# A fused attention and routed-expert kernel: three rotating bank pairs for scores and maxima, and a new order of the step

## The chip, the cores and the metric

The kernel runs on one core of a Trainium2 chip. The metric is the device time of one execution in microseconds. Its engines work side by side, each through a queue of its own in program order, and are held together by semaphores: TensorE (PE; its weight loads are listed as PEld), VectorE (DVE), ScalarE (ACT), GpSimd (POOL), and SyncE (SP), which only issues transfers. PSUM is the memory that TensorE writes: eight banks of 512 fp32 numbers in each of 128 partitions.

## The reference

The input `x` has 16 samples of 256 tokens with 128 channels. Three things are added:

```
xn  = layernorm(x)
out = x + attention(xn) + ffn(xn)

attention: Q, K, V = relu(xn @ W + b)           16 heads of 8 channels
           S = Q K^T / sqrt(8), masked by key and causally
           P = softmax(S) * query_mask
           layernorm(P V + xn) * gamma + beta
ffn:       h = rmsnorm(xn) * rms_weight
           top 2 of 8 experts by softmax(h @ gate_w^T), their weights normalised
           xn + sum over the 2 of  w * ((silu(h w1^T) * (h w3^T)) w2^T)      inner width 448
```

## The kernel before

The preamble loads `x`, normalises it (VectorE bound, until about 120 us) and turns it into `XNT` with the channels in partitions. Then follow the attention steps, one for each sample, and behind them 39 tiles of 256 token rows, gathered by expert, through the feed-forward part (`tile`), and an end that adds it all up.

**Exact scores in bf16.** Queries and keys are fp32. Each is split into three bf16 parts, written to DRAM (`scr_parts`, L342) and read back so that the products of the parts stand as 48 rows of one contraction per head (`q_ops`, `k_ops`, L325), with rows behind them for the key mask (L319), for the causal block and for the row's maximum (L332). `q_ops` and `k_ops` hold 16 heads in two halves of the partitions, so that two matmuls, `j` = 0 and 1, use different rows of the array.

**Two passes over the scores.** `max_unit` (L1057, L1069) makes scores with the queries in partitions, and VectorE's `reduce` takes the row maximum from them (L789). There are six maximum units per sample (`UNITS`), two with eight heads by 128 queries and keys, four with four heads by 256 keys. They all use one pair of banks, `MAX_BANKS`, so each waits for the reduction of the one before (`maxima_ready`). The maxima are turned (`turn_maxima`, L1160), copied by ScalarE (L601, L602), split in two on GpSimd (`part_max`, L453) and sent into the rows of `q_ops` (L332), so that the second pass gives scores less their maximum. `exp_scores` is this second pass, with the keys in partitions: four groups of four heads, each an early part (`EARLY`, keys 0 to 127 by all queries, two banks) and a late part (`LATE`, keys 128 to 255 by queries 128 to 255, half of two banks). ScalarE takes the exponential of each part (L581, L583). `weigh` (L1105, L1109) multiplies the result with the values, which carry a column of ones for the denominator, into `OUT`; ScalarE copies it to `out_t` (L591), `turn` (L1123) turns it, and VectorE's `attended` divides (L796 to L813). `mask_diagonals` adds the causal mask to a block with four small matmuls.

**The step.** Step `t` works on several samples at once: it projects sample `t + 4` (`project`, L1145, L1146; copies on ScalarE L613, L614; `split` on GpSimd L460 to L464; parts to DRAM L342), reads the operands of `t + 3` (L319, L325) and the tokens of `t + 2` (L312), takes the maxima of `t + 2`, projects the values of `t + 1` and turns its maxima, makes scores, exponentials and outputs of `t`, and divides the outputs of `t - 1`. The steps run from -4 to 15, those from 3 to 10 as a loop of two turns by four steps. The order in each engine's queue is written out by hand in `do`. On TensorE it is: score group 0, maxima 0, turn of maxima, group 1, maxima 1, weigh 0, project, group 2, maxima 2, weigh 1, values, group 3, maxima 3, weigh 2, turn, maxima 4, weigh 3, maxima 5. On VectorE: reductions 0 to 2, values, reduction 3, `attended`, reductions 4 and 5; the routing (`logits`, `choose`, `rank`, `place`, `tile_experts`) is put between them in steps -1 to 2. On GpSimd: `part_max`, `split`, five row scatters into the experts' slots (L487, from step 3 on, 64 in all). The tile stage reads slots, so SP waits for all scatters before its first tile load.

Of the kernel before, what the change touches and what calls it, by code (L numbers as in the profile page):

```python
# [27 lines left out]
MROW = FROW + 2  # L28
ROWS = MROW + 2
# [49 lines left out]
def build(nc, x, wq, bq, wk, bk, wv, bv, gamma, beta, rms_w, gate_wt, w13, w2t, out):  # L79
    with ExitStack() as ctx:  # L80
# [59 lines left out]
        exp_early = [sb(f"p0_{i}", [P, 4, T]) for i in range(2)]  # L140
        exp_late = [sb(f"p1_{i}", [P, 4, P]) for i in range(2)]
        quo += [p[:].rearrange("p a t -> p (a t)").rearrange("p (t c) -> p t c", c=C) for p in exp_early]
# [29 lines left out]
        silu = [p[:].rearrange("p (a b) t -> p a (b t)", b=2) for p in exp_late]  # L172
        gated_t = exp_early
# [12 lines left out]
        TILE_IN = LATE[:, 1, 0:ST]  # L186
        TURNED_TILE = LATE[:, 0, :].rearrange("p (h c) -> p h c", c=32)
        ROUTED = LATE[:, 0, 0:NT * E_].rearrange("p (t e) -> p t e", e=E_)
# [17 lines left out]
        early_scores_ready, late_scores_ready, max_scores_ready, weighed, outputs_turned = sem("early_scores_ready"), sem("late_scores_ready"), sem("max_scores_ready"), sem("weighed"), sem("outputs_turned")  # L206
        maxima_copied, qk_copied, early_exp_ready, late_exp_ready, outputs_copied = sem("maxima_copied"), sem("qk_copied"), sem("early_exp_ready"), sem("late_exp_ready"), sem("outputs_copied")
# [19 lines left out]
        GATE_BANKS, UP_BANKS = [EARLY[:, 0:2, :], EARLY[:, 2:4, :]], [MAX_BANKS[:, i, :].rearrange("p (c t) -> p c t", c=2) for i in range(2)]  # L227
# [3 lines left out]
        N_AUG = 16 * 2 * 3  # L231
        N_TOP = 16 * 2 * 2
        N_WRITTEN = 16 * 6
        UNITS = 6
# [38 lines left out]
        def _(sp):  # L273
# [29 lines left out]
            def do(at, has, t):  # L303
# [9 lines left out]
                if has(3):  # L313
                    w = at(3)
                    if not w.first4:
                        sp.wait_ge(late_scores_ready, w.before(4, 4, n=4))
# [334 lines left out]
        def _(dve):  # L651
# [226 lines left out]
            def do(at, has, t):  # L878
# [35 lines left out]
                if t == 2:  # L914
                    place(1)
# [412 lines left out]
```

## Time and profile before

| | |
|---|---|
| median of three runs | 702.22 us (695.72 to 703.25) |
| profiled execution | 699.19 us |
| its span | 697.0 us, mean granted TensorE clock 0.907 |
| TensorE busy | 476.0 us, 68% of the span |
| VectorE busy | 478.5 us, 69% |
| ScalarE busy | 244.4 us, 35% |
| GpSimd busy | 276.4 us, 40% |
| bytes moved | 85.22 MB, 122 GB/s on average |

All durations below come from the profiled execution. A line of the timeline view reads: start, duration of the group of like instructions, engine, line of the kernel, operation, output and input, count; in brackets how long the engine had been idle and what ended that. Matmul durations overlap, so distances between starts tell what a group costs. The granted clock is given as a share: 1.00 is 2.4 GHz, 0.50 is 1.2 GHz.

### The profile page before, as it was taken

How to read it: one execution, taken by the hardware profiler on the slowest of the kernel's cores; microseconds unless marked ns; L12 is line 12 of the kernel's file. 1: busy time of each engine (PE TensorE's matmuls, PEld its weight loads, DVE VectorE, ACT ScalarE, POOL GpSimd, SP SyncE). 2: the span in 40 equal slices, each digit the busy share in tenths (PEclk: the TensorE clock that was granted, in tenths of full speed). 3: DMA queues.
4: the chain of work that ended last, by engine and by line, in shares of the span. 5: the costliest groups of instructions: out<-in, count | busy, mean ns of one | idle time of the engine just before them, and what ended most of it. 6: DMA issues, size and time to landing. Idle time of an engine off the chain costs nothing.

```text
span 697.0 us, 13395 instructions
## 1 busy us (share of the span) xinstructions
PE 476.0 (68%) x4297; PEld 338.7 (49%) x4297; DVE 478.5 (69%) x967; ACT 244.4 (35%) x514; POOL 276.4 (40%) x319
## 2 busy tenths in 40 slices
PE   0001076366887788688887777989899899899930
PEld 0000075144554455455554545767667667767720
DVE  5999998357576655365556623688888888888515
ACT  0046433023454544454444571222222222222200
POOL 7126771033322644254555350433433443344330
PEclk9999999998778988798888998999999999999985
DMA  5008999845333554355455013555464554554539
GB/s 144 9 0 98 138 66 51 196 100 113 80 63 93 143 123 124 92 120 120 119 126 142 22 53 127 168 170 164 137 167 148 145 166 145 157 154 150 160 104 292
DMA packets 105087, 85.22 MB, mean 122 GB/s; under 512 B 18733, under 2 KB 91762, under 8 KB 105042
## 3 DMA queue, kind: packets, MB, share of 16 engines
q1 hardware_dynamic: 100498, 75.22, 48.5%
q0 software_dynamic: 4544, 9.38, 4.1%
q8 instruction: 31, 0.51, 0.3%
q14 instruction: 14, 0.11, 0.1%
HBM read 52.65 MB, written 29.33 MB: 118 GB/s over the span
## 4 chain that ended last, share of the span: by engine, by line
PE 36%; DVE 33%; issue 11%; DMA 6%; POOL 5%; SPq 4%; ACT 3%; DVEq 2%; POOLq 0%; ACTq 0%
DVE row_max L789 7%; PE EARLY L1236 5%; PE MAX_BANKS L1069 4%; PE OUT L1105 4%; PE MAX_BANKS L1242 3%; PE OUT L1278 3%; PE MAX_BANKS L1057 3%; DVE XN L752 3%; PE EARLY L1081 2%; PE MISC L1145 2%; POOL y_tok L513 2%; DMA tmp<-in_w 2%; SPq L342 2%; DVE tmp L667 2%; PE OUT L1109 1%
## 5 line engine op out<-in xcount | busy, mean ns | idle before, releaser
L789 DVE TENSOR_REDUCE row_max<-MAX_BANKS 128x4 f32<-128x1024 f32 (+1 forms) x96 | 117.5, 1224 | 103.2 <-PE MAX_BANKS L1057 102.1
L1236 PE MATMUL EARLY<-tmp 128*128 128x256 f32 x312 | 87.4, 404 | 23.2 <-DVE tmp L1004 15.1
L1069 PE MATMUL MAX_BANKS<-k_ops,q_ops 51*128 51x256 bf16 (+1 forms) x512 | 47.0, 297 | 64.1 <-DVE row_max L789 55.3
L581 ACT ACTIVATE p<-EARLY 128x1024 f32<-128x1024 f32 x64 | 66.3, 1036 | 54.7 <-PE EARLY L1057 47.3
L513 POOL DMA_INDIRECT y_tok<-values,aux x78 | 76.4, 979 | 17.7 <-issue 15.4
L1278 PE MATMUL OUT<-p,tmp 128*128 128x256 f32 (+1 forms) x312 | 81.4, 392 | 0.0
L1236 PEld LDWEIGHTS EARLY<-tmp 128*128 128x128 f32 x312 | 55.0, 196 | 42.2 <-issue 30.5
L487 POOL DMA_INDIRECT slots<-tmp,slot x64 | 62.4, 975 | 17.9 <-issue 17.3
L1040 PE MATMUL EARLY<-ident,XN 128*128 128x128 f32 x32 | 7.8, 424 | 89.0 <-DVE XN L754 70.4
L1242 PE MATMUL MAX_BANKS<-tmp 128*128 128x256 f32 x234 | 66.5, 395 | 0.0
L511 POOL TENSOR_TENSOR tick<-zero 128x1 f32<-128x1 f32 x39 | 7.4, 190 | 146.6 <-DVE values L997 146.6
L1278 PEld LDWEIGHTS OUT<-p,tmp 128*128 128x128 f32 (+1 forms) x312 | 53.0, 189 | 17.0 <-issue 12.9
L1069 PEld LDWEIGHTS MAX_BANKS<-k_ops,q_ops 51*128 51x128 bf16 x512 | 20.6, 112 | 78.6 <-DVE row_max L789 61.3
L460 POOL TENSOR_TENSOR rest<-qk_full,part 128x512 f32<-128x512 f32 x16 | 20.0, 1249 | 81.8 <-ACT qk_full L614 81.8
L1242 PEld LDWEIGHTS MAX_BANKS<-tmp 128*128 128x128 f32 x234 | 46.8, 200 | 7.1
L1040 PEld LDWEIGHTS EARLY<-ident,XN 128*128 128x128 f32 x32 | 6.5, 228 | 89.4 <-issue 86.1
L981 DVE TENSOR_TENSOR p<-p,MAX_BANKS 128x512 f32<-128x512 f32 x39 | 26.8, 688 | 28.1 <-PE MAX_BANKS L1242 14.0
L1105 PE MATMUL OUT<-p,values 128*32 128x256 f32 x512 | 45.7, 433 | 0.0
L633 ACT ACTIVATE p<-EARLY 128x512 f32<-128x512 f32 x39 | 23.3, 598 | 60.1 <-PE EARLY L1236 60.1
L453 POOL TENSOR_TENSOR mpart<-mfull,mpart 16x256 bf16<-16x256 f32 x16 | 10.6, 659 | 84.8 <-ACT mfull L602 84.8
L643 ACT COPY out_t<-OUT 128x256 f32<-128x256 f32 x39 | 14.5, 372 | 70.0 <-PE OUT L1278 70.0
L1057 PE MATMUL MAX_BANKS<-mq,diag 64*128 64x128 bf16 (+1 forms) x384 | 38.8, 288 | 0.0
(208 smaller groups left out, 1010.1 us busy)
## 6 DMA issues: line engine op xcount, KB each, us to landing
tmp<-in_w SPq DMA_DIRECT2D x39, 448.0 KB, 3.6
tmp<-in_w2t SPq DMA_DIRECT2D x39, 256.0 KB, 2.7
scr_parts<-part SPq DMA_DIRECT2D x32, 192.0 KB
q_ops<-scr_parts SPq DMA_DIRECT2D x32, 192.0 KB
k_ops<-scr_parts SPq DMA_DIRECT2D x32, 192.0 KB
slots<-out_t SPq DMA_DIRECT2D x1, 5070.0 KB, 41.0
tmp<-slots SPq DMA_DIRECT2D x39, 130.0 KB, 2.7
scr_parts<-part SPq DMA_DIRECT2D x32, 128.0 KB
```

The lines of the kernel that those rows point to most:

```text
L487: nc.gpsimd.indirect_dma_start(out=slots, out_offset=bass.IndirectOffsetOnAxis(ap=slot[i][:, t:t + 1], axis=0), in_=slot_rows[:, t, :], in ...
L513: nc.gpsimd.indirect_dma_start(out=y_tok, out_offset=bass.IndirectOffsetOnAxis(ap=aux[w.r][:, s, 0:1].bitcast(I32), axis=0), in_=result[w. ...
L581: nc.scalar.activation(exp_early[g % 2][:], EARLY[:], ACT.Exp, scale=SCALE).then_inc(early_exp_ready, 1)
L633: nc.scalar.activation(silu[0], GATE_BANKS[0], ACT.Silu).then_inc(silu_ready, 1)
L789: nc.vector.reduce_max(top_of, MAX_BANKS[:].rearrange("p j (h k) -> p j h k", h=n), AXX).then_inc(maxima_ready, 1)
L981: TT(u[:, 0:2, :], silu[0], UP_BANKS[0], ALU.mult).then_inc(gated_ready, 1)
L1057: last = mm(diagonals[j][:, :, first:first + QB], diag[rows, one:one + P], moving[rows, 0:n, QB * j:QB * j + QB], start=False, stop=first ...
L1069: mm(banks[j][:, i, :], q[j][0:MROW, first + i, q0:q0 + P], k[j][0:MROW, first + i, 0:width], start=(i == 0), stop=False, skip_group_check ...
L1105: mm(o[32 * i:32 * i + 32, :], va[:, 0, 4 * g + i, :], exp_early[g % 2][:, i, :], start=(g % 2 == 0), stop=False, skip_group_check=True)
L1236: last = mm(GATE_BANKS[h][:, q, :], wt[:, 2 * h + q, :], tile_t[w.par], start=(q == 0), stop=True, skip_group_check=True)
L1242: last = mm(UP_BANKS[h][:, q, :], wt[:, 4 + 2 * h + q, :], tile_t[w.par], start=(q == 0), stop=True, skip_group_check=True)
L1278: last = mm(OUT[:, 0, :], w2_s[w.par][k, q, :], gated_t[w.par][k, q, :], start=(q == 0), stop=(q == 3))
```

## The change

- The six banks of `EARLY`, `LATE` and `MAX_BANKS` become three pairs, `SCORES[0..2]`. A score group of four heads becomes two units of two heads (X0 to X7), each a bank pair with the early and the late part side by side, 384 columns in a bank. Maximum units M0 to M5 use the same pairs, by a written table (`SCORE_BANKS`); `TAKEN_BY` says whose reader must be done before a pair is written again, and `banks_free` waits for it.
- One exponential per score unit, 768 elements, into `exps`; `weigh` reads both parts from there and waits once.
- TensorE's order becomes: X0, X1, M0, turn of maxima, X2, M1, weigh 0, X3, M2, X4, project, M3, X5, M4, weigh 1, X6, values, X7, M5, weigh 2, turn, weigh 3. VectorE's: five reductions, values, the sixth reduction, `attended`, and in step 1 both `rank` parts behind it. ScalarE's follows the units.
- The key mask's two transfers become one, and the four for the maximum rows two, each with a row in either half of the partitions.
- `ROUTED` moves to the output bank, with new waits ahead of the first sample's M0, M2 and first weighing.
- `silu`, `gated_t` and two scratch tiles lie in `exps`.

```diff
+XW = T + P
...
+        exps = [sb(f"exps{i}", [P, 2, 2, XW]) for i in range(2)]
...
-        EARLY = ctx.enter_context(nc.psum_tensor("EARLY", [P, 4, T], F32))
-        LATE = ctx.enter_context(nc.psum_tensor("LATE", [P, 2, 512], F32))
-        MAX_BANKS = ctx.enter_context(nc.psum_tensor("MAX_BANKS", [P, 2, 512], F32))
+        SCORES = [ctx.enter_context(nc.psum_tensor(f"SCORES{i}", [P, 2, 512], F32)) for i in range(3)]
+        EARLY = SCORES[0][:].rearrange("p j (i t) -> p (j i) t", t=T)
+        TILE_IN = SCORES[2][:, 1, 0:ST]
+        TURNED_TILE = SCORES[2][:, 0, :].rearrange("p (h c) -> p h c", c=32)
+        ROUTED = OUT[:, 0, :].rearrange("p (t e) -> p t e", e=E_)
...
+        SCORE_BANKS = {"X0": 0, "X1": 1, "M0": 2, "X2": 0, "M1": 1, "X3": 2, "M2": 0,
+                       "X4": 1, "M3": 2, "X5": 0, "M4": 1, "X6": 2, "X7": 0, "M5": 1}
+        TAKEN_BY = {"X0": (("X", 7, -1), ("M", 2, -1)), "X1": (("M", 5, -1), ("X", 4, -1)), "X2": (("X", 0, 0),),
+                    "X3": (("M", 0, 0), ("X", 6, -1)), "X4": (("M", 1, 0), ("X", 1, 0)), "X5": (("M", 2, 0), ("X", 2, 0)),
+                    "X6": (("M", 3, 0), ("X", 3, 0)), "X7": (("X", 5, 0),),
+                    "M0": (("X", 6, -1), ("M", 3, -1)), "M1": (("X", 1, 0), ("M", 5, -1)), "M2": (("X", 2, 0), ("M", 2, -1)),
+                    "M3": (("X", 3, 0), ("M", 0, 0)), "M4": (("X", 4, 0), ("M", 1, 0)), "M5": (("M", 4, 0),)}
...
-                    for j in range(2):
-                        sp.dma_start(k_ops[w.r][j][KROW:KROW + 1, :, :],
-                                     mine.unsqueeze(1).broadcast_to([1, NH, T])).then_inc(operands_in[w.r], 16)
+                    sp.dma_start(k_full[w.r][KROW:KROW + 65:64, :, :],
+                                 mine.unsqueeze(1).broadcast_to([2, NH, T])).then_inc(operands_in[w.r], 16)
...
-                    for j in range(2):
-                        for r in range(2):
-                            sp.dma_start(q_ops[w.r][j][MROW + r:MROW + r + 1, :, :],
-                                         mpart[NH * j:NH * j + NH, r, :]).then_inc(max_parts_in[w.par], 16)
+                    for r in range(2):
+                        sp.dma_start(q_full[w.r][MROW + r:MROW + r + 65:64, :, :],
+                                     mpart[:, r, :]).then_inc(max_parts_in[w.par], 16)
...
+                def exp_of(w, x):
+
+                    act.wait_ge(scores_ready, w.all(GROUPS, x + 1))
+                    if x % 2 == 0 and not (w.zero and x < 4):
+                        act.wait_ge(weighed, w.all(4, x // 2 - 1))
+                    nc.scalar.activation(exps[x // 2 % 2][:, x % 2], SCORES[SCORE_BANKS[f"X{x}"]][:, :, 0:XW],
+                                         ACT.Exp, scale=SCALE).then_inc(exp_ready, 1)
...
                 top(2)
-                if has(1):
-                    values_of(at(1))
                 if t in (0, 2):
                     (choose if t == 0 else place)(0)
                 top(3)
-                if has(-1):
-                    attended(at(-1))
...
+                top(4)
+                if has(1):
+                    values_of(at(1))
+                top(5)
+                if has(-1):
+                    attended(at(-1))
                 if t == 1:
...
+            def banks_free(unit, at, has):
+
+                for kind, n, back in TAKEN_BY[unit]:
+                    if kind == "X" and has(back):
+                        return pe.wait_ge(exp_ready, at(back).all(GROUPS, n + 1))
+                    if kind == "M" and has(2 + back):
+                        return pe.wait_ge(maxima_ready, at(2 + back).all(UNITS, n + 1))
...
+            def exp_scores(w, x):
                 q, k = q_ops[w.r], k_ops[w.r]
...
+                banks = SCORES[SCORE_BANKS[f"X{x}"]]
+                for j in range(2):
+                    mm(banks[:, j, 0:T], k[j][:, x, 0:P], q[j][:, x, :], start=True, stop=False, skip_group_check=True)
+                for j in range(2):
+                    mm(banks[:, j, T:XW], k[j][:, x, P:T], q[j][:, x, P:T], start=False, stop=False, skip_group_check=True)
+                halves = [banks[:, j, :].rearrange("p (a t) -> p a t", a=2)[:, :, 0:P] for j in range(2)]
+                mask_diagonals(halves, mk, 2).then_inc(scores_ready, 1)
...
+                scores(0)
+                scores(1)
                 maxima(0)
                 if has(1):
                     turn_maxima(at(1))
-                if has(0):
-                    exp_scores(at(0), 1)
+                scores(2)
                 maxima(1)
-                if has(0):
-                    weigh(at(0), 0)
+                weighted(0)
+                scores(3)
+                maxima(2)
+                scores(4)
                 if t is None or t >= -1:
                     project()
...
+                maxima(3)
+                scores(5)
+                maxima(4)
+                weighted(1)
+                scores(6)
                 if has(1):
                     project_values(at(1))
...
+                scores(7)
+                maxima(5)
+                weighted(2)
                 if has(-1):
                     turn(at(-1), at(1) if has(1) else None)
...
-                maxima(4)
-                if has(0):
-                    weigh(at(0), 3)
-                maxima(5)
+                weighted(3)
```

## Rows read from the trace of the kernel before

**Rows 1.** Windows: from:to, length, busy per engine (count), clock, DMA share, GB/s.

```profile
126.60:156.60 30.00, 17.21 (x155) 9.69 (x157) 16.05 (x16) 3.73 (x9) 5.43 (x5) 1.00 0.59 135
156.60:218.00 61.40, 45.54 (x597) 28.09 (x597) 42.60 (x80) 26.16 (x49) 16.68 (x15) 0.76 0.43 96
218.00:371.60 153.60, 122.49 (x1793) 77.81 (x1791) 84.63 (x127) 77.88 (x144) 77.11 (x85) 0.83 0.48 119
371.60:399.80 28.20, 23.21 (x383) 15.21 (x384) 18.32 (x28) 14.49 (x24) 11.05 (x12) 0.86 0.26 61
440.00:660.00 220.00, 201.30 (x909) 155.67 (x909) 182.78 (x546) 60.52 (x140) 86.37 (x122) 0.98 0.54 156
230.40:245.40 15.00, 11.57 (x199) 7.46 (x199) 9.40 (x14) 8.55 (x16) 9.04 (x10) 1.00 0.62 144
```

**Rows 2.** Timeline of ScalarE: the mark of step 3 and the last one.

```profile
218.00 0.37 ACT L601 ACTIVATE mpart<-MISC 16x256 bf16<-16x256 f32 x1 [1.89 <-PE MISC L1160]
...
399.83 0.36 ACT L601 ACTIVATE mpart<-MISC 16x256 bf16<-16x256 f32 x1
```

**Rows 3.** Timeline of TensorE at the turn of the loop.

```profile
283.72 0.61 PE L1081 MATMUL EARLY<-q_ops,k_ops 53*128 53x256 bf16 x4 [3.53 <-issue]
...
286.68 0.60 PE L1069 MATMUL MAX_BANKS<-k_ops,q_ops 51*128 51x128 bf16 x7 [1.61 <-issue]
```

**Rows 4.** Waits, 213 to 385 us: who for whom, us in total, times, longest.

```profile
DVE row_max L789 <- PE MAX_BANKS L1057: 64.4, 49, 6.4
```

**Rows 5.** Timeline of TensorE, a step at the full clock.

```profile
230.44 0.39 PE L1069 MATMUL MAX_BANKS<-k_ops,q_ops 51*128 51x256 bf16 x4 [2.25 <-DVE row_max L789]
...
232.28 0.40 PE L1069 MATMUL MAX_BANKS<-k_ops,q_ops 51*128 51x128 bf16 x8 [0.77 <-DVE row_max L789]
...
236.62 0.39 PE L1081 MATMUL EARLY<-q_ops,k_ops 53*128 53x256 bf16 x4
...
237.19 0.38 PE L1069 MATMUL MAX_BANKS<-k_ops,q_ops 51*128 51x256 bf16 x4
...
237.61 0.64 PE L1105 MATMUL OUT<-p,values 128*32 128x256 f32 x8
...
245.43 0.39 PE L1069 MATMUL MAX_BANKS<-k_ops,q_ops 51*128 51x256 bf16 x4 [2.17 <-DVE row_max L789]
```

**Rows 6.** Timeline of VectorE in the same step.

```profile
242.14 0.19 DVE L796 TENSOR_SCALAR den<-MISC 128x32 f32<-128x32 f32 x1 [0.23 <-PE MISC L1123]
...
244.15 1.22 DVE L789 TENSOR_REDUCE row_max<-MAX_BANKS 128x4 f32<-128x1024 f32 x1
```

**Rows 7.** Timeline of TensorE, a like piece at the lower clock.

```profile
353.26 0.61 PE L1069 MATMUL MAX_BANKS<-k_ops,q_ops 51*128 51x128 bf16 x8 [0.83 <-DVE row_max L789]
...
359.88 0.39 PE L1081 MATMUL EARLY<-q_ops,k_ops 53*128 53x256 bf16 x4
```

**Rows 8.** Timeline of ScalarE: an exponential of each kind.

```profile
238.32 1.04 ACT L581 ACTIVATE p<-EARLY 128x1024 f32<-128x1024 f32 x1
239.22 0.62 ACT L583 ACTIVATE p<-LATE 128x512 f32<-128x512 f32 x1
```

**Rows 9.** Timeline of GpSimd: split, scatter, maximum's rest.

```profile
361.63 1.16 POOL L460 TENSOR_TENSOR rest<-qk_full,part 128x512 f32<-128x512 f32 x1 [5.38 <-ACT qk_full L614]
...
364.85 1.01 POOL L487 DMA_INDIRECT slots<-tmp,slot  x1 [0.16 <-issue]
...
372.37 0.66 POOL L453 TENSOR_TENSOR mpart<-mfull,mpart 16x256 bf16<-16x256 f32 x1 [1.41 <-ACT mfull L602]
```

**Rows 10.** Timeline of SP's queue: parts out, maximum rows.

```profile
364.72 4.02 SPq L342 DMA_DIRECT2D scr_parts<-part  x6
...
373.41 2.73 SPq L332 DMA_DIRECT2D q_ops<-mpart  x4
```

**Rows 11.** DMA queues, 401 to 405 us: packets, MB, share of 16 engines.

```profile
q1 hardware_dynamic: 64, 0.02, 2.2%
```

**Rows 12.** Chain of waits ahead of the first unit: start, us, what.

```profile
122.31 4.29 DMA k_ops<-scr_parts
```

More of the change, by code:

```diff
@@ L603, in do @@
                 if has(0):
[L604 removed]
+                    exp_of(at(0), 2)
+                    exp_of(at(0), 3)
+                    exp_of(at(0), 4)
                 if has(4):
@@ L909, in do @@
                     chosen()
+                if t == 2:
+                    place(1)
+                top(4)
[4 more added lines that the diff above has]
+                    attended(at(-1))
                 if t == 1:
@@ L1059, in mask_diagonals @@
                 return last
+            def banks_free(unit, at, has):
[4 more added lines that the diff above has]
+                        return pe.wait_ge(maxima_ready, at(2 + back).all(UNITS, n + 1))
             def max_unit(w, u):
                 q, k = q_ops[w.r], k_ops[w.r]
-                if not (w.zero and u == 0):
-                    pe.wait_ge(maxima_ready, w.all(UNITS, u))
                 n, width, first, q0 = (4, P, 4 * u, 0) if u < 2 else (2, T, 2 * u - 4, P)
-                banks = [MAX_BANKS[:, j, :].rearrange("p (h k) -> p h k", h=n) for j in range(2)]
+                banks = [SCORES[SCORE_BANKS[f"M{u}"]][:, j, :].rearrange("p (h k) -> p h k", h=n) for j in range(2)]
                 for i in range(n):
@@ L1101, in weigh @@
                     pe.wait_ge(outputs_copied, w.all(2, g // 2))
-                va, o = values[w.par], OUT[:, 0, :]
-                pe.wait_ge(early_exp_ready, w.all(4, g + 1))
-                for i in range(4):
-                    mm(o[32 * i:32 * i + 32, :], va[:, 0, 4 * g + i, :], exp_early[g % 2][:, i, :],
+                if w.zero and g == 0:
+                    pe.wait_ge(logits_ready, 1)
+                va, o, e = values[w.par], OUT[:, 0, :], exps[g % 2]
+                pe.wait_ge(exp_ready, w.all(GROUPS, 2 * g + 2))
+                for c in range(4):
+                    mm(o[32 * c:32 * c + 32, :], va[:, 0, 4 * g + c, :], e[:, c % 2, c // 2, 0:T],
                        start=(g % 2 == 0), stop=False, skip_group_check=True)
-                pe.wait_ge(late_exp_ready, w.all(4, g + 1))
-                for i in range(4):
-                    last = mm(o[32 * i:32 * i + 32, P:T], va[:, 1, 4 * g + i, :], exp_late[g % 2][:, i, :],
+                for c in range(4):
+                    last = mm(o[32 * c:32 * c + 32, P:T], va[:, 1, 4 * g + c, :], e[:, c % 2, c // 2, T:XW],
                               start=False, stop=True, skip_group_check=True)
@@ L1131, in maxima, with scores, weighted @@
                             pe.wait_ge(operands_in[w.r], w.own4(N_AUG))
-                        max_unit(w, u)
+                        if w.zero and u == 0:
+                            pe.wait_ge(key_mask_row_ready, 1)
+                        if w.zero and u == 2:
+                            pe.wait_ge(xn_turned_copied, 2 * CH)
+                        banks_free(f"M{u}", at, has)
+                        max_unit(w, u)
+                def scores(x):
+                    if has(0):
+                        w = at(0)
+                        if x == 0:
+                            pe.wait_ge(max_parts_in[w.par], w.own(N_TOP))
+                        banks_free(f"X{x}", at, has)
+                        exp_scores(w, x)
+                def weighted(g):
+                    if has(0):
+                        weigh(at(0), g)
                 def project():
```

92 lines of the change are left out of this document (21 added, 71 removed).

## The prediction

> **What bounds the kernel now.** I read by stages first. The attention part runs from the first maximum unit to the last scatter, and four stretches of it carry the sum; the routed experts behind it are a dense stage of their own [rows 1]. The kernel has no step marker, so I take one instruction that runs once a step, the copy of the turned maxima on ScalarE (L601); call it the mark; two of the 16 are shown [rows 2]. The stretches are cut at marks: the second at 156.6, three steps on 218.0, nine on 371.6, two on 399.8, the last [rows 1]. The nine steps take 153.6 us, 17.1 each, and 3.53 + 1.61 us of that is one stall at the loop's turn in which TensorE waited for nothing that the profile shows [rows 3]; without it 16.5.
>
> In that stretch the longest waits are one pair: VectorE's reduction waits for TensorE's maximum unit, 64.4 us in 49 times, and TensorE for the reduction [rows 4]. There is one bank pair for maxima, so unit, reduction, unit alternate, and TensorE's queue is in order: scores, weighing and projections stand behind the waiting unit. One step at the full clock shows it from fifth unit to fifth unit, 230.44 to 245.43: 15.0 us, of which TensorE waited 2.17 and 0.77 for the reduction in the two rows shown [rows 5] and was busy 11.57 [rows 1]. The 2.17 is VectorE doing the division of the outputs ahead of a reduction whose scores are long there (242.14 to 244.15) [rows 6]. So neither engine is the bound; the hand-over is. Other steps take 17 because the clock is at its lower level for a part: a like piece (first unit to third score group) takes 4.34 us at 2.4 GHz and 6.62 at 1.2 [rows 5, 7], and over the nine steps the mean is 0.83 [rows 1]. It falls just after the long wait.
>
> **The work that is kept.** A score group of two head pairs is 8 + 8 matmuls before, and two units of 4 + 4 after; columns and weights are equal, 0.57 us per group (236.62 to 237.19), 0.29 per unit [rows 5]. Exponentials: 1.04 + 0.62 us per group; 768 elements lie half way between 1024 and 512, so 0.83 each, 8 × 0.83 = 6.64 against 4 × 1.66 = 6.64 [rows 8]. I cost both at nothing. ROUTED moves to the output bank and two one-time waits are added ahead of the first sample; they are done by then, nothing.
>
> **The new step, walked** from its first score unit at the full clock. TensorE: unit pair 0.57 per two, a maximum unit 0.42 (237.19 to 237.61) or 0.54, weighing 0.8, projection 1.07, values 0.92, turn of outputs 0.61, turn of maxima 0.32 [rows 5]. The pieces that have no row of their own are what is left of the 11.6. A unit's reader starts 0.55 us after it (an estimate: 0.28 of the last matmul, and what precedes it); a reduction that ends at 245.37 releases TensorE at 245.43, 0.06 [rows 5, 6]. X0, X1 at 0; M0 at 0.6, its reduction from 1.75, since VectorE still divides the last sample's outputs; the turn of maxima waits for that division, 0.2. Then X2, M1 at 2.0 (reduction 3.0 to 4.2), W0, X3, M2 at 3.65 (to 5.4), X4 waits 0.2 for M1's bank, projection to 5.6, M3 (6.2 to 7.4), X5, M4 at 6.3 (to 8.65), W1, X6, values 7.9 to 8.8, X7, M5 at 9.1, which finds M4's bank just free (reduction 9.65 to 10.9, behind the new values), W2, turn, W3 to 11.7 or a little more. Division from 11.1 to 13.4, which is the 1.75 of the next step. **Period 11.8 to 12.0**, with TensorE busy all but 0.3 of it.
>
> **Who else must keep up.** VectorE: 9.40 busy in the step at full clock, with six reductions, values and division [rows 1]; with the gaps inside the division and the wait for the values 10.3. GpSimd: split 3.2, five scatters 6.4, maximum's rest 0.8: 10.4, and it waits for the queries' copies 1.5 us; it fits by little [rows 9]. ScalarE: 8.55 busy in that step [rows 1]. SP's queue: 17 issues, six of them 4.02 and four 2.73, 0.68 each at most: 11.6 before; three issues fewer: 9.5 after [rows 10]. The path from projection to the first unit two steps on: projection and copies 2.8, split 3.2, out 4.0, landing of the parts 2.5 (an estimate, somewhat over half of the next), operands in 2.5, landing 4.3, as ahead of the very first unit [rows 12]: 19.3 us. The new step leaves 2 × 11.8 − 4.0 = 19.6, since the projection starts at 4.6 and M0 at 0.6. The slack was 10 us; now it is 0.3 to 1, as the period comes out.
>
> The merged rows can land later. In a quiet stretch the four old maximum transfers took 64 packets and 2.2% of 16 engines for 4 us, 0.02 us a packet [rows 11]. Split over fewer engines, 8 rows in sequence would cost some 0.2 us, against 1.4 us of issue saved; nothing is late. Beside it the Trainium skill (DMA: Bandwidth & Descriptors, Why a DMA increments its semaphore by 16 and not by 1) says that a transfer's engines are the largest number up to 16 that divides the slowest dimension of both sides: two for the merged rows where the old ones had eight. By that rule the sum gets the same 0.2 us, off the path.
>
> **The clock.** I take 12.4 for the period: 12.0, and the lower level for a part of one step in six or so at 6.62 − 4.0 = 2.6 us each (4.34 less a small wait in it). What speaks for it: in the expert stage TensorE is busy 201 of 220 us and the clock is 0.98 [rows 1], while in this stage the fall follows a 2 us wait that the new order does not have. The bounds are 11.8 (never) and 11.8 + 2.6 = 14.4, 14.8 with the waits that the gaps bring back (every step).
>
> **The sum**, stretch by stretch.
> A and B, first unit to second mark, 30.0 us with VectorE busy 16.05 [rows 1]: unit and reduction alternate here too, with nothing else to do; three banks leave VectorE's 16, but the next sample's maximum rows stand behind operand loads on SP and hold X0, some 4.3 us: 20.3, gain 9.7.
> C, three steps, 61.4 with VectorE busy 42.6 [rows 1]: routing sits on VectorE there, whose hand-overs keep some 13 of its 19 idle us (the ranks' round trip holds the last weighing and then the next turn of maxima): 55.6, gain 5.8. Bounds 0 and 12.
> D, nine steps: 9 × 12.4 + 5.1 stall + 0.7 of lag from routing = 117.4 against 153.6: 36.2.
> E, two steps without projection and split, 28.2: VectorE's 10.3 bounds them, 11.0 each: 6.2.
> Behind the last mark [rows 2] the end is GpSimd's: the maximum's rest and nine scatters at 1.28, 12.3 us, and their landing, before the first tile is loaded; TensorE's last sample takes less, and what it saves there is worth nothing. The expert stage has the same operations on other addresses.
> Gain 57.9; 699.19 − 57.9 = **641 us**. The profiled run lies 3 us under the median of the three runs shown and inside them; I add nothing.
>
> **Rivals.**
> 1. The clock still falls every step (0.20). D 9 × 14.8 + 5.8 = 139.0, E 26.0, C 4: gain 30.5, **669 us**. Against it: no wait over 0.3 us is left. For it: falls also came in steps with less wait, and they were not tied to one place. The Trainium skill (TensorE: Matmul & The Clock Gate, A second HAM failure mode: psum-queue depth-cycling) has a kernel whose cycling through PSUM banks left TensorE many short pauses and the clock going up and down; by that rule this change would land here.
> 2. A feeder is the bound (0.13): operands or GpSimd, whose margins are 0.3 to 1.5 us, while DMA's 0.48 share rises to 0.66 by the same bytes in less time. Period 14.0: D 131.8, gain 21.8; with A, B, C and 5 for E 42: **657 us**.
> 3. The wait only moves (0.04): X4 and M3 wait for the reductions as the units did, VectorE starting each step late. Within 1%, **699 us**.
> 4. Slower (0.03): the lower level throughout, since steps 0 to 2 leave TensorE idle and it never rises. 11.7 × 6.62 / 4.0 = 19.4, the 11.57 with its waits: D 179.7, +26; E +8; less A and B 9.7: **723 us**. It turns to a loss from a period of 18 on. Against it: the clock rose within dense work before.
>
> Forecast 0.60. Low end: period 11.8, C at 12 and the loop stall gone, 41.6 + 12 + 5.1 + 15.9 = 75, taken at 73: 626; high end at 668, which leaves out half of rival 1 and what lies above. Within 1% (7 us) is what a measurement of this kernel can't tell from no change. Faster 0.93, same 0.04, slower 0.03.
>
> **What would show it.** Right: marks 12 to 13 us apart in D, waits of TensorE for reductions under 10 us in D, clock over 0.93, second mark near 147, the stretch behind the last mark unchanged. Wrong: the maximum unit or X4 waiting over 0.5 us a step; the first maximum or score unit released by a transfer; GpSimd without idle time; the clock at 0.83; C at 61.

## The result, and the profile after

The changed kernel takes 633.8 us (median of four runs, 632.95 to 635.05) against 701.67 beside it: a ratio of 0.908, 95% interval 0.9035 to 0.9124. The profiled execution took 634.23 us, its span is 632.4. Forecast were 641 us and a range of 626 to 668.

The same windows as in [rows 1], moved with the marks (from:to, length, busy per engine, clock, DMA share, GB/s):

```profile
126.00:145.40 19.40, 12.93 (x149) 8.04 (x147) 15.17 (x16) 3.73 (x9) 4.90 (x5) 0.82 0.69 154
145.40:196.30 50.90, 39.96 (x603) 25.45 (x599) 42.65 (x77) 26.58 (x51) 17.53 (x16) 0.83 0.49 120
196.30:309.30 113.00, 102.92 (x1791) 68.24 (x1791) 85.20 (x130) 78.20 (x145) 74.48 (x83) 0.97 0.65 159
309.30:332.30 23.00, 20.38 (x380) 13.25 (x378) 17.94 (x28) 14.82 (x26) 13.82 (x15) 1.00 0.43 110
375.00:595.00 220.00, 202.75 (x908) 156.63 (x908) 182.49 (x545) 60.23 (x139) 85.49 (x119) 0.97 0.53 156
```

TensorE is busy 102.92 us of 113.00 where it was 122.49 of 153.60, by the same 1,791 or so matmuls: 20 us of its busy time were the lower clock, the mean clock having risen from 0.83 to 0.97. VectorE's 85.20 is what it was, in 41 us less. Cut where the clock changes, the nine steps show one fall only, for 6.8 us, and it stands at the loop's turn:

```profile
196.30:245.30 49.00, 43.48 (x761) 28.80 (x763) 37.86 (x59) 33.32 (x63) 33.23 (x37) 1.00 0.69 162
245.30:252.10 6.80, 4.43 (x54) 2.63 (x54) 1.50 (x2) 2.96 (x5) 1.87 (x3) 0.50 0.53 139
252.10:309.30 57.20, 55.01 (x983) 36.81 (x975) 45.84 (x70) 41.92 (x77) 39.37 (x44) 1.00 0.64 159
```

| stretch | before | forecast | after |
|---|---|---|---|
| A, B: about first unit to second mark | 30.0 | 20.3 | 19.4 |
| C: three routing steps | 61.4 | 55.6 | 50.9 |
| D: nine steps | 153.6 | 117.4 | 113.0 |
| E: two steps | 28.2 | 22.0 | 23.0 |
| last mark to the end of the span | 297.2 | 297.2 | 300.1 |

The waits in D (who for whom, us in total, times, longest), first of the kernel before (218 to 371.6 us), then of the changed one, to be held against [rows 4]:

```profile
DVE row_max L789 <- PE MAX_BANKS L1057: 59.9, 45, 6.4
...
PEld MAX_BANKS L1069 <- DVE row_max L789: 29.0, 26, 2.5
...
PE MAX_BANKS L1069 <- DVE row_max L789: 25.2, 19, 2.3
```

```profile
DVE row_max L796 <- PE SCORES L1063: 17.8, 25, 6.9
...
PEld SCORES L1089 <- DVE row_max L796: 3.2, 11, 0.9
...
PE SCORES L1089 <- DMA q_ops<-mpart: 1.4, 2, 1.3
...
PE SCORES L1089 <- DVE row_max L796: 1.0, 2, 0.6
```

VectorE's wait for a maximum unit fell from 59.9 us in these nine steps (64.4 in the wider window of [rows 4]) to 17.8. TensorE's matmuls waited 25.2 us for a reduction and now wait 1.0, its weight loads 29.0 and now 3.2 (the two overlap and can't be added). What TensorE waits for instead is small and once in a while a transfer, the maximum rows ahead of the first score unit. VectorE through one such step, seen as in [rows 6]:

```profile
219.94 1.22 DVE L796 TENSOR_REDUCE row_max<-SCORES 128x8 f32<-128x1024 f32 x1
221.32 1.23 DVE L796 TENSOR_REDUCE row_max<-SCORES 128x8 f32<-128x1024 f32 x1 [0.17 <-PE SCORES L1063]
222.83 1.23 DVE L796 TENSOR_REDUCE row_max<-SCORES 128x4 f32<-128x1024 f32 x1 [0.28 <-PE SCORES L1063]
224.61 2.36 DVE L796 TENSOR_REDUCE row_max<-SCORES 128x4 f32<-128x1024 f32 x2 [0.56 <-PE SCORES L1063]
227.23 0.49 DVE L895 TENSOR_SCALAR values<-MISC 128x128 f32<-128x128 f32 x2 [0.27 <-PE MISC L1190]
227.87 1.23 DVE L796 TENSOR_REDUCE row_max<-SCORES 128x4 f32<-128x1024 f32 x1
229.24 0.19 DVE L804 TENSOR_SCALAR den<-MISC 128x32 f32<-128x32 f32 x1
...
231.59 2.59 DVE L796 TENSOR_REDUCE row_max<-SCORES 128x8 f32<-128x1024 f32 x2 [0.27 <-PE SCORES L1063]
```

The first reduction starts at 219.94 and the next step's at 231.59, 11.65 us later. The line at 224.61 is the fourth and fifth without a gap, the sixth follows the values at once (227.87), and the division (229.24) closes the step, where it stood ahead of a reduction before. One of the nine steps holds the loop's turn and took 18.3 us. The other eight took 11.8 us on average, five of them 11.3 to 11.7 and three 12.2 to 12.7. The turn itself is still there, as in [rows 3]:

```profile
245.18 0.33 PE L1089 MATMUL SCORES<-q_ops,k_ops 53*128 53x256 bf16 x2 [3.56 <-issue]
...
248.72 0.61 PE L1081 MATMUL SCORES<-k_ops,q_ops 51*128 51x128 bf16 x8 [2.37 <-issue]
```

It was 3.53 + 1.61 us and is 3.56 + 2.37.

### The profile page after: what moved, and what is told of

Read it like the earlier page. It is cut to its first block, busy times and chain, and to the rows that moved or that the text cites. A ratio compares the mean times of both kernels' runs of the same rounds, so it can differ in the third digit from the quotient of the medians.

```text
span 632.4 us, 13415 instructions
## 1 busy us (share of the span) xinstructions
PE 447.9 (71%) x4297; PEld 326.3 (52%) x4297; DVE 477.3 (75%) x967; ACT 245.2 (39%) x514; POOL 277.2 (44%) x319
## 4 chain that ended last, share of the span: by engine, by line
PE 33%; DVE 29%; DMA 11%; issue 9%; SPq 7%; POOL 5%; ACT 3%; DVEq 1%; ACTq 0%; POOLq 0%
PE SCORES L1250 7%; PE SCORES L1256 5%; PE OUT L1292 4%; PE OUT L1107 3%; DMA tmp<-in_w 3%; DVE XN L759 3%; SPq L348 3%; DVE row_max L796 3%; PE SCORES L1063 2%; PE SCORES L1081 2%; POOL slots L493 2%; DMA q_ops<-mpart 2%; PE SCORES L1089 2%; DMA scr_parts<-part 2%; DVE tmp L674 2%
## 5 line engine op out<-in xcount | busy, mean ns | idle before, releaser
L796 DVE TENSOR_REDUCE row_max<-SCORES 128x4 f32<-128x1024 f32 (+1 forms) x96 | 115.3, 1221 | 38.6 <-PE SCORES L1063 36.4
L586 ACT ACTIVATE exps<-SCORES 128x768 f32<-128x768 f32 x128 | 100.7, 814 | 31.2 <-PE SCORES L1063 30.1
L1250 PE MATMUL SCORES<-tmp 128*128 128x256 f32 x312 | 89.7, 413 | 23.3 <-DVE tmp L1010 14.2
L519 POOL DMA_INDIRECT y_tok<-values,aux x78 | 76.5, 981 | 17.7 <-issue 13.4
L1292 PE MATMUL OUT<-exps,tmp 128*128 128x256 f32 (+1 forms) x312 | 81.4, 392 | 0.0
L1250 PEld LDWEIGHTS SCORES<-tmp 128*128 128x128 f32 x312 | 56.5, 201 | 42.8 <-issue 30.1
L1256 PE MATMUL SCORES<-tmp 128*128 128x256 f32 x234 | 68.7, 406 | 0.0
L1292 PEld LDWEIGHTS OUT<-exps,tmp 128*128 128x128 f32 (+1 forms) x312 | 53.0, 189 | 17.0 <-issue 12.9
L1081 PE MATMUL SCORES<-k_ops,q_ops 51*128 51x256 bf16 (+1 forms) x512 | 40.2, 260 | 21.1 <-DMA k_ops<-scr_parts 7.9
L1256 PEld LDWEIGHTS SCORES<-tmp 128*128 128x128 f32 x234 | 48.3, 206 | 7.7
L1089 PE MATMUL SCORES<-q_ops,k_ops 53*128 53x256 bf16 x256 | 36.8, 284 | 13.3 <-DVE row_max L796 5.8
L1107 PE MATMUL OUT<-exps,values 128*32 128x256 f32 x512 | 42.8, 407 | 1.4 <-ACT exps L586 1.4
L1063 PE MATMUL SCORES<-mk,diag 64*128 64x128 bf16 x512 | 36.7, 222 | 0.0
```

Of the source, the lines that this page charges most:

```text
L519: nc.gpsimd.indirect_dma_start(out=y_tok, out_offset=bass.IndirectOffsetOnAxis(ap=aux[w.r][:, s, 0:1].bitcast(I32), axis=0), in_=result[w. ...
L586: nc.scalar.activation(exps[x // 2 % 2][:, x % 2], SCORES[SCORE_BANKS[f"X{x}"]][:, :, 0:XW], ACT.Exp, scale=SCALE).then_inc(exp_ready, 1)
L796: nc.vector.reduce_max(top_of, SCORES[SCORE_BANKS[f"M{u}"]][:].rearrange("p j (h k) -> p j h k", h=n), AXX).then_inc(maxima_ready, 1)
L1063: last = mm(diagonals[j][:, :, first:first + QB], diag[rows, one:one + P], moving[rows, 0:n, QB * j:QB * j + QB], start=False, stop=first ...
L1081: mm(banks[j][:, i, :], q[j][0:MROW, first + i, q0:q0 + P], k[j][0:MROW, first + i, 0:width], start=(i == 0), stop=False, skip_group_check ...
L1089: mm(banks[:, j, 0:T], k[j][:, x, 0:P], q[j][:, x, :], start=True, stop=False, skip_group_check=True)
```

## The experiments

Times of runs on one chip are compared by their ratio to the kernel before on that chip: it ran at 695.18, 694.68 and 697.1 us beside the three sets below, each time with a spread of 7 to 12 us. The changed kernel run again beside the second set gave 633.58 us, ratio 0.9115 (0.906 to 0.917).

**The reference again.** No edit.

> The changed kernel itself, as the reference on this chip for the three beside it: a ratio near 0.908 to the kernel before. Its nine steps take 113 us and the stretch from the last mark to the end 300; if the 3 to 4 us that the expert stage lost in the profiled run are where the clock's low stretches happened to fall, this run shows another value there, 296 to 300.

Its nine steps took 115.0 us by the marks (113.1 in the first profile) and its last stretch 295.8 instead of 300.1. So the 3 us that the end lost in the first profile are not the change's: they came and went with the same code. The clock over the expert stage, from the first tile load to the end, was 0.91 in the first profile and 0.92 in this one.

**Order without rotation.**

```diff
-        SCORE_BANKS = {"X0": 0, "X1": 1, "M0": 2, "X2": 0, "M1": 1, "X3": 2, "M2": 0, ...
+        SCORE_BANKS = {**{f"X{x}": x % 2 for x in range(8)}, **{f"M{u}": 2 for u in range(6)}}
+        TAKEN_BY = {**{f"X{x}": (("X", x - 2, 0),) if x > 1 else (("X", x + 6, -1),) for x in range(8)},
+                    **{f"M{u}": (("M", u - 1, 0),) if u else (("M", 5, -1),) for u in range(6)}}
```

> The changed kernel with its new order and transfers, but without the rotation of the maxima: the six maximum units all use the third bank pair and each waits for the reduction before it, and the score units alternate between the other two pairs. Theory (rotation and order each carry about half): walking the step with this wait puts M1 1.0 us late, M2 0.3, M4 1.15, and the period at 14.2 us against 11.8, so nine steps cost 21 us more; with 5 for the first steps, where unit and reduction alternate again, about 660 us in all, and TensorE's clock over the nine steps falls from 0.97 towards 0.85. Rival 1 (the order alone did it, because the division no longer stands ahead of a reduction): under 645 us. Rival 2 (the order is worth nothing without the third pair): 685 us or more.

667.84 us, ratio 0.9637 (0.9586 to 0.9688). The walk was right to a line: TensorE's waits in one step (timeline, idle before in brackets) fall on M1, M2 and M4.

```profile
236.59 0.40 PE L1077 MATMUL SCORES<-k_ops,q_ops 51*128 51x128 bf16 x8 [0.80 <-DVE row_max L792]
...
238.54 0.39 PE L1077 MATMUL SCORES<-k_ops,q_ops 51*128 51x256 bf16 x4 [0.15 <-DVE row_max L792]
...
242.19 0.39 PE L1077 MATMUL SCORES<-k_ops,q_ops 51*128 51x256 bf16 x4 [1.04 <-DVE row_max L792]
```

The nine steps took 133.6 us, 133.7 by the walk's 14.2 and the turn. That agreement is partly luck: six of the steps took 13.4 to 13.7 us, as the waits came out a little shorter than walked, and the first (16.8) and the one behind the turn (14.7) made up for it. So of the 0.092 of the whole change 0.036 come without the rotation, and the rotation gives the rest, 0.052 to 0.056 by the two measurements of the changed kernel. The 0.036 belong to the new order together with the smaller score units and their single exponentials, which no run here tries alone. One part of the expectation missed: the clock over the nine steps is 0.95, not 0.85. It was at 1.2 GHz for 3.4 us in the first step, behind a wait of 2.80 us, and for 10.2 us at the loop's turn. In the steps between (213 to 264 us) and behind (274.4 to 339) it was 1.00, so waits of 0.8, 0.15 and 1.04 us in a step did not bring it down; [rows 5] had one of 2.17 in a step. Since the clock is nearly that of the changed kernel, most of the 19 to 21 us between the two in nine steps is waiting itself.

**The division back ahead of a reduction.** TensorE's turn of the outputs and third weighing go ahead of the sixth maximum unit with it.

```diff
-                top(5)
                 if has(-1):
                     attended(at(-1))
+                top(5)
...
-                maxima(5)
                 weighted(2)
                 if has(-1):
                     turn(at(-1), at(1) if has(1) else None)
+                maxima(5)
```

> The changed kernel with VectorE's division of the outputs put back ahead of a reduction, the sixth, and TensorE's turn of the outputs and third weighing ahead of the sixth maximum unit for it. Theory: the sixth reduction then ends 3.6 us later (about 14.5 us after the start of the step), and the next step's second score unit needs its bank pair at 0.3 of that step, so TensorE waits some 2.3 us once a step: period 14.0 us, nine steps 20 us more, about 660 us, with the clock falling again after that wait. Rival (three pairs hide a reduction wherever it stands): within 4 us of the changed kernel's 634.

647.31 us, ratio 0.9335 (0.9284 to 0.9385): 0.022 to 0.026 above the changed kernel, 15 to 18 us, so both the theory's 26 and the rival's 4 miss in size. The wait is where the theory puts it, on the second score unit of a step, about once a step:

```profile
224.32 0.28 PE L1089 MATMUL SCORES<-q_ops,k_ops 53*128 53x256 bf16 x2 [1.80 <-DVE row_max L796]
...
237.27 0.40 PE L1089 MATMUL SCORES<-q_ops,k_ops 53*128 53x256 bf16 x2 [1.71 <-DVE row_max L796]
```

```profile
PE SCORES L1089 <- DVE row_max L796: 14.9, 10, 1.8
```

In ten waits 14.9 us, 1.8 at most, instead of 2.3 each. The second of the timeline's rows is at the lower clock already (0.40 us for what took 0.28); in other steps, as in the first row, the clock stayed up after an equal wait. The nine steps took 130.6 us: 19.1 with the turn and 13.9 on average in the other eight, as walked, at a clock of 0.92. Against the changed kernel that is 16 to 18 us more where the theory had 20. The profiled run is 5 us above the median, so it can't tell where the rest of the theory's 26 went missing. Three pairs do not hide a reduction that the division delays; the place of the division, with TensorE's order that fits it, is part of what the order gives.

**The transfers, split again, and merged in the kernel before.** Back to two and four transfers a step in the one, the reverse in the other.

```diff
-                    sp.dma_start(k_full[w.r][KROW:KROW + 65:64, :, :],
-                                 mine.unsqueeze(1).broadcast_to([2, NH, T])).then_inc(operands_in[w.r], 16)
+                    for j in range(2):
+                        sp.dma_start(k_ops[w.r][j][KROW:KROW + 1, :, :],
+                                     mine.unsqueeze(1).broadcast_to([1, NH, T])).then_inc(operands_in[w.r], 16)
...
-                        sp.dma_start(q_full[w.r][MROW + r:MROW + r + 65:64, :, :],
-                                     mpart[:, r, :]).then_inc(max_parts_in[w.par], 16)
+                        for j in range(2): ...
```

> The changed kernel with the mask and maximum rows in separate transfers again, 17 issues a step on SP instead of 14. Theory: SP needs 11.6 us a step instead of 9.5, near the period of 11.8, the operands' path grows by up to 2 us from a margin of about 1, and the first unit starts 0.7 us later: 638 to 645 us. Rival 1 (SP's queue is hidden also so): 634 to 636. Rival 2 (a merged transfer lands later than two separate ones, because fewer engines carry it, and holds X0, which waited for these rows in a few steps): 629 to 633, faster than the changed kernel.

> The kernel before with the merged transfers alone. Theory: SP and its transfers end nowhere in the steps of 17 us; only the first unit starts about 1 us earlier: 700 us, a ratio of 0.995 to 1.0. Rival (the rows' transfers held something in the steps before too): 3 us or more per hundred faster or slower, under 690 or over 710 us.

Split again: 635.63 us, ratio 0.9159 (0.9101 to 0.9216), which is rival 1's figure and can't be told from the changed kernel's 0.908 and 0.9115. In its nine steps there is a trace of the queue's narrowness, 117.9 us against 113.0 and 115.0 by the marks, with the maximum rows holding the first score unit a little longer:

```profile
PE SCORES L1091 <- DMA q_ops<-mpart: 3.4, 5, 1.0
```

3.4 us against 1.4 and 1.9 us in the two profiles of the merged kernel; the rest of the 3 to 5 us is not accounted for. Merged in the kernel before: 698.6 us, ratio 1.0052 (1.0016 to 1.0088), no gain but 0.5% of loss, where 0.995 to 1.0 was expected. In its profile the nine steps took 160.4 us at a clock of 0.79, against 153.6 at 0.83 in [rows 1]; whether the merging has to do with that is not shown. Nor did the first unit, which I expected 1 us earlier, move clearly: in the changed kernel it starts at 124.1 us with the rows split, and at 124.1 and 125.5 in the two profiles with them merged. The later landing that the Trainium skill's rule (DMA: Bandwidth & Descriptors, Why a DMA increments its semaphore by 16 and not by 1) allows for did not show: the merged kernel waits less for these rows, not more.

**What bounds the new step.** First TensorE's side: no mask in the maximum units.

```diff
-                mask_diagonals([b[:, :, width - P:width] for b in banks], mq, n).then_inc(max_scores_ready, 1)
+                last.then_inc(max_scores_ready, 1)
```

> The changed kernel without the causal mask in the maximum units, so that the row maximum runs over a few keys more: the small matmuls left out cost 0.31 us in each of two units and 0.2 in each of four, 1.4 us of TensorE's issue a step. Theory (TensorE's issue is the bound of the new step, VectorE 1.2 us below it): period 11.6 to about 10.6, nine steps 9 us less, 10 to 14 in all: 620 to 624 us. Rival (VectorE's chain of reductions, values and division is the bound): period and total unchanged within 2 us.

622.65 us, ratio 0.896 (0.8897 to 0.9024), the 11 us that the theory asked for, and yet not for its reason. The marks around the loop's turn stand at 231.02 and 242.21: step 6 to 7 took 11.2 us instead of 18.3, though the loop is there. Some 7 of the 9 us by which the nine steps are shorter (105.7 against 115.0) are that stall. Without it a step went from 12.0 to 11.7 us, not to 10.6. The kernel without the loop, further down, has the masks and no stall either: its nine steps took 107.0 us, 1.4 more than these, and its median is the same (622.55 us). So the 1.4 us of masks a step are worth 0.15 to 0.3 us a step in the profiles and nothing that can be told in the whole; nearly all of the 11 us go with the stall. The waits late in the loop say what came in between:

```profile
DVE row_max L796 <- PE SCORES L1081: 5.4, 10, 2.0
...
PE SCORES L1089 <- DMA q_ops<-mpart: 2.6, 3, 1.9
...
PEld SCORES L1089 <- DVE row_max L796: 2.0, 7, 0.4
```

TensorE now waits for the maximum rows 2.6 us in three times, its weight loads wait for reductions 2.0 us in seven, and VectorE still waits 5.4 us for units: what TensorE no longer issues, it waits for, and several chains end at nearly the same time.

Then VectorE's side: the sixth reduction twice.

```diff
+                if u == 5:
+                    if not w.zero:
+                        dve.wait_ge(spare_written, w.before(1))
+                    nc.vector.reduce_max(spare[:], SCORES[SCORE_BANKS[f"M{u}"]][:].rearrange("p j (h k) -> p j h k", h=n),
+                                         AXX).then_inc(spare_written, 1)
```

> The changed kernel with 1.24 us more for VectorE in every step: the sixth reduction is done twice, first into a spare tile. Leaving the masks out of the maximum units (1.4 us of TensorE) shortened the steps by 0.3 us each only, so TensorE is not the bound by itself. Theory (TensorE, VectorE and the path over GpSimd and SP are level at 11 to 11.6 us): a step grows by 0.3 to 0.7 us where TensorE was full and by 1.2 in the three routing steps, 8 to 14 us in all. Rival 1 (VectorE's chain is the bound in every step): 1.24 us in each of 16 steps, 20 us. Rival 2 (VectorE has room): under 4 us.

637.64 us, ratio 0.9147 (0.909 to 0.9203), against 0.9115: 2 to 4 us for 20 us of added work, within what cannot be told from nothing in the medians, and so on rival 2's side (under 4). By the marks the nine steps took 118.9 us, 4 to 6 more, so a step grew by 0.4 to 0.6: the theory's figure there, less than its 8 to 14 in sum. Last GpSimd's side: two scatters a step instead of five.

```diff
-                    for n in range((t - CH + 1) * SCATTERS, min((t - CH + 2) * SCATTERS, 2 * NT)):
+                    counts = [2] * 9 + [15, 15, 16, 0]
+                    k = t - CH + 1
+                    for n in range(sum(counts[:k]), sum(counts[:k + 1])):
```

> The changed kernel with two scatters a step in steps 3 to 11 instead of five, and the rest in steps 12 to 14. Read by the marks of steps 3 to 12 alone, as the end grows by what is put off. Theory (in these steps GpSimd's 10.4 us, with the landings behind it, hold the maximum rows, for which the first score unit waits in some steps): the nine steps shrink from 113 to 115 us to 110 or less and the score unit's waits for these rows go. Rival (GpSimd is hidden): the nine steps stay within 1 us.

The nine steps took 112.5 us against 113.0 and 115.0, with GpSimd busy 50.7 us in them instead of 74.5: hidden, the rival. (The whole took 658.86 us, since the scatters put off stand at the end.) Still TensorE waited 1.0 us for the maximum rows, once. So no single engine is the bound. By its busy time TensorE is nearest, with 102.9 of 113, but 1.4 us less of it in a step gives 0.3 at most, and 1.2 us more for VectorE costs 0.5. The feeders are not far: in the kernels without the stall (without masks, and without the loop) the waits of TensorE's matmuls for the maximum rows were 3.9 and 3.2 us in nine steps, against 1.4 and 1.9.

**The end of the attention part.**

```diff
-                    for n in range((t - CH + 1) * SCATTERS, min((t - CH + 2) * SCATTERS, 2 * NT)):
+                    counts = [5] * 9 + [7, 7, 5, 0]
+                    k = t - CH + 1
+                    for n in range(sum(counts[:k]), sum(counts[:k + 1])):
```

> The changed kernel with GpSimd's scatters spread otherwise: seven instead of five in steps 12 and 13, where it has no split to make, five in step 14 and none in step 15. Theory (behind the last mark the end is GpSimd's): four scatters of 1.28 us leave that stretch, the first tile's rows are loaded 5 us earlier and the first expert matmul starts some 3 us earlier, when TensorE's last sample is done: 3 us less in all. Rival (TensorE's and ScalarE's last sample ends there anyway): under 1 us.

627.68 us, ratio 0.9036 (0.8978 to 0.9095), 5.9 us under the changed kernel beside it, where 3 were expected. The tile rows are loaded at 340.08 instead of 346.08. The first expert matmuls of the changed kernel beside it, then of this one:

```profile
351.28 2.08 PE L1250 MATMUL SCORES<-tmp 128*128 128x256 f32 x4 [2.51 <-DMA tmp<-in_w]
353.14 1.91 PE L1256 MATMUL SCORES<-tmp 128*128 128x256 f32 x4
```

```profile
347.84 1.10 PE L1252 MATMUL SCORES<-tmp 128*128 128x256 f32 x4 [1.21 <-DVE tmp L1012]
348.78 1.03 PE L1258 MATMUL SCORES<-tmp 128*128 128x256 f32 x4
```

They start 3.4 us earlier, and they run at the full clock, 1.10 us for four matmuls instead of 2.08; ahead of them the engine had waited 1.21 us, and not 1.18 and 2.51 with two short matmuls between. That second part was not in my sum.

**Without the loop.** The 20 steps are written out.

```diff
-            for t in range(-4, 3):
+            for t in range(-4, 16):
                 do(lambda off: When((t + off) // 4, (t + off) % 4, 4), lambda off: 0 <= t + off < B, t)
-            with eng.Fori(0, 2) as j:
-                for s in range(3, 7):
-                    do(lambda off: When(j + (s + off) // 4, (s + off) % 4, 4), lambda off: True, None)
```

> The changed kernel with the eight looped steps written out, so that no engine jumps. Theory: the stall in which TensorE waited for nothing shown, 3.6 + 2.4 us at the loop's turn, belongs to the jump, and goes: step 6 to 7 takes 12 us instead of 18.3, 6 us less in all. Rival (it is the loading of code, which a straight line needs as well): within 1 us, with stalls elsewhere.

622.55 us, ratio 0.8963 (0.8905 to 0.9022): 11 us faster where 6 were expected; by the marks 9.2 at the last of them. Step 6 to 7 takes 11.4 us, no stall has come in its stead, and the clock over the nine steps is 1.00. The jump as such does not cost it: the kernel without the masks has the jump and not the stall. That one executes 768 instructions less. The transfers of code (queue, packets, MB, share) say more. In the whole execution they are 31 for the changed kernel and 20 for the one without masks:

```profile
q8 instruction: 31, 0.51, 0.4%
```

```profile
q8 instruction: 20, 0.33, 0.2%
```

The packets that are gone are those of the loop's second turn. From 245 to 287 us the changed kernel loads seven; from 237 to 287 us the kernel without masks, in its second turn then, loads none. The unrolled one loads seven in that time as well (28 in all), and does not stall:

```profile
q8 instruction: 7, 0.11, 1.1%
```

```profile
q8 instruction: 7, 0.11, 1.0%
```

So neither the jump alone nor the loading alone brings the stall. It stands where a jump leads to code that is loaded a second time, and 6% fewer instructions (768 of 13,415) were enough for the loop's code not to be loaded again. Which length decides I did not measure.

**Both, and the tile loop too.** Both edits above in the first; in the second this one as well:

```diff
-            with eng.Fori(0, B // 2) as i:
-                for s in range(2, 6): ...
+            for j in range(0, NM + 1):
+                k = j - 2
+                do(lambda off: When((j + off) // 4, (j + off) % 4, 4), lambda off: 0 <= j + off < NM,
+                   (When(k // 4, k % 4 // 2, 2), k % 2) if 0 <= k < 2 * B else None)
```

> The changed kernel with both improvements, the eight looped attention steps written out and the scatters spread. Each alone gave 11.0 and 5.9 us against the changed kernel beside it; they lie in different stretches, so the sum holds: 616 to 618 us, ratio about 0.888. Rival (the expert stage gives the second back, since the clock's low stretches fall elsewhere): 621 to 623.

> The same with the loop over the expert tiles written out as well. Theory (the loop's turn costs there too: the clock had four low stretches of 3.4 us, each about 51 us, two turns, after the last): 2 to 8 us faster than the kernel with the attention steps alone written out. Rival (the tile loop's turns are hidden by the queues, as no stall of TensorE over 2.2 us stands in that stage): within 1 us of it, or slower, as more code is loaded beside the weights.

Both: 618.76 us, ratio 0.8881 (0.8829 to 0.8933), the ratio expected. With the loop over the expert tiles written out as well: **609.41 us, ratio 0.8742 (0.8686 to 0.8799)**, the fastest version, 9.4 us under the other and 24 under the changed kernel. The 2 to 8 us expected were too few; the last mark stands at 325.2 and 326.2 in the two, so all of it lies behind it, 293.3 and 281.1 us long. From 352 to 580 us, with the tile loop and without (the window, then the longest wait of the weight loads with the loop, and the like one without):

```profile
352.00:580.00 228.00, 208.71 (x945) 161.50 (x944) 186.27 (x553) 62.78 (x146) 87.29 (x123) 0.98 0.53 155
PEld SCORES L1247 <- issue: 30.1, 33, 2.2
```

```profile
352.00:580.00 228.00, 214.82 (x991) 165.93 (x989) 188.57 (x563) 65.58 (x152) 93.12 (x130) 1.00 0.54 158
PEld SCORES L1243 <- issue: 4.2, 10, 0.8
```

The weight loads' waits for nothing shown fell from 30.1 to 4.2 us, and the clock no longer falls. Loading code again is not what was saved here: in this window the kernel with the loop loads two packets of code over queue q8 and the one without eight. Both kernels give something back in one step of the attention part. A likely cause, which no run tests, is that GpSimd must let the first 32 scatters land before it goes on; the unrolled kernel with the old spread waits 1.9 us there and has no such step:

```profile
PE SCORES L1082 <- DMA q_ops<-mpart: 4.6, 4, 3.0
...
POOL tmp L479 <- DMA slots<-tmp,slot: 3.5, 1, 3.5
```

The step between the marks 288.66 and 303.32 takes 14.7 us there, where TensorE waits up to 3.0 for the maximum rows; the like step of the other takes 15.1.

## Why the prediction was right, and where it was not

The mechanism held: the hand-over between TensorE and VectorE on one bank pair, with the division in front of a reduction, bounded the steps: with either of them back a part of the gain is lost, 0.052 to 0.056 and 0.022 to 0.026 of the ratio. Point by point:

- **The walk of the new step**, 11.8 to 12.0 us: 11.8 on average without the turn (12.1 in the rerun), and X4, M5 and the division where they were put. Its wrong statement is that TensorE would be the bound, busy all but 0.3 us: taking work from it shortened the step by a fifth of that work at most.
- **The clock** is the term of D that was mis-sized: I let it fall in one step of six, for a period of 12.4, beside the stall; it fell at the stall alone (0.50 for 6.8 us) and was 1.00 in the steps before and behind it. D gained 40.6 instead of 36.2. Rival 1 had the fall in every step. The Trainium skill (TensorE: Matmul & The Clock Gate, A second HAM failure mode: psum-queue depth-cycling) has a kernel whose cycling through PSUM banks left TensorE many short pauses and its clock going up and down. The trace does not bear that out here: with three rotating pairs TensorE's matmuls, the stall apart, waited at most 0.6 us for a reduction, 0.2 for an exponential and 1.3 for a transfer, and the clock stayed up.
- **Stretch C** was mis-sized too, by more in proportion: 50.9 for 55.6. I kept 13 us of VectorE's idle time for the round trip of the ranks; 8.3 were left (50.90 less 42.65). Which of its hand-overs was costed too high no run separates.
- **A and B**: 19.4 for 20.3, with the first score unit released by the maximum rows, as written. But they held it 0.57 us (the row below) and not 4.3. The 4.2 us in which VectorE was idle are mostly six short waits for units, so it is luck that the size agrees.

```profile
143.39 0.28 PE L1089 MATMUL SCORES<-q_ops,k_ops 53*128 53x256 bf16 x2 [0.57 <-DMA q_ops<-mpart]
```

- **E**: 23.0 for 22.0.
- **Behind the last mark** I expected no change. The first tile load came 14.2 us after the mark instead of 16.0, and the expert stage took 4.8 us longer in the profiled run (its clock 0.91, 0.93 before); in the rerun the whole stretch is 1.4 us shorter than before. It moves by some 4 us from run to run of one kernel. That the first expert matmuls run at the lower clock is not the reason, as they do so in both runs.
- **The merged transfers** were given nothing in D and are worth nothing that can be told in the whole, 0 to 5 us by the marks. The 0.3 to 1 us of margin for the operands held. Rival 2's feeders did show, but as waits of 1 to 2 us in nine steps, and of 3 to 5 once the stall was gone.
- **The stall at the turn** was rightly kept in the sum. It was the largest single piece left, and it was no fixed cost: the kernels without it are 11 us faster.

The forecast is 7 us above the profiled run and the median: C was 4.7 and D 4.4 too long, A and B 0.9, against which E and the end took back 4; the rest is the first unit's earlier start.

## What to carry to other kernels

When two engines alternate on one buffer and each shows the other as its longest wait, walk one step with the buffer's reader and writer decoupled: starts, durations and hand-overs from the timeline gave the new period to 0.2 us. A third buffer and the queue's order are one change: a long item in front of a reader's next item brought a quarter of the gain back as loss with all three pairs in place. And ask of every wait that the profile puts down to nothing whether a loop turns there, and whether its code is loaded again in the second turn; writing two loops out gave another 20 us.

## What the runs showed of the hardware

- The clock after a wait: the first expert matmuls after waits of 1.18 and 2.51 us ran at 1.2 GHz (2.08 us for four), after one of 1.21 us at 2.4 GHz (1.10). Steps with three waits of at most 1.05 us kept 1.00 of the clock. Of the steps with one wait of 1.7 to 1.8 us some fell to 1.2 GHz (0.40 us for two matmuls at 237.27) and some did not (0.28 at 224.32).
- The turn of a loop over four attention steps stalled TensorE for 6 us in one kernel and not at all in one with 768 instructions fewer. The first loaded seven packets of code in the second turn, the other none, and straight code loaded seven without a stall.
- One reduction more in each of 16 steps, 20 us of work for VectorE, which is busy 75% of the changed kernel's span, cost 2 to 4 us.
